# A two-layer graph network on one Trainium2 core: square roots ahead of a clearing, scratch laid out anew, attention logits on GpSimd

## The chip, the cores and the metric

The kernel runs on one core of one Trainium2 chip. The metric is the device time of one execution in microseconds (us). A core has TensorE (PE in the profile), VectorE (DVE), ScalarE (ACT), GpSimd (POOL) and SyncE (SP, here a queue for transfers only). They run unsynchronized and wait for each other on semaphores.

## What is computed

3125 nodes with 1024 features and 50000 edges sorted by target (`dst`). Layer 0 is graph attention with 4 heads of 256 columns, layer 1 a weighted graph convolution. Only this part of layer 0 matters here:

```python
xp = (x @ W).reshape(N, H, C)
e = leaky_relu(a_src[src] + a_dst[dst], 0.2)        # the logits, one per edge and head
m = segment_max(e, dst)
ee = exp(e - m[dst])
out = segment_sum(xp[src] * ee, dst) / segment_sum(ee, dst)
```

Layer 1 scales each node's row by `fsrc = 1 / sqrt(deg_out * w_out)` before its own sum over edges. Both layers end in a bias, a ReLU, a residual and a layer norm.

## The kernel before, in words

The edges are cut into blocks of 128 (one edge per partition), the targets into 49 windows of 64 nodes. A "visit" is one block against one window; there are 440. Every per-edge quantity is a tile of 128 partitions by 450 columns (one per visit), times 4 heads: 1800 columns.

The program is written by hand, one block per engine; each engine runs its own list in order, and `then(...)` on VectorE makes the next instruction wait for the one before. The parts in order of time:

1. **Index work** and the scores of every node (until about 121 us).
2. **The projection**, 25 steps (until 541 us). In step n TensorE computes 128 rows of `x @ W` (L588), then spreads the scores to edges and counts degrees with small products (L597 to L607). VectorE prepares the one-hot tiles for these (L1007 to L1019, which wait for a broadcast from DRAM by SyncE's queue) and takes the results (L1025 to L1032, `spread_taken`). Before, VectorE's 25 steps are a loop of 5 passes with 5 steps in each, whose operand offsets are computed in registers. GpSimd meanwhile fetches scores of source nodes with 296 indirect transfers (L465).
3. **The softmax stretch** (about 542 to 612 us). TensorE turns the source scores (L622, `as_turned`). VectorE multiplies the segment breaks `brk` by a large number (L1045) and reduces them (L1048), makes the histogram sums (L1052 to L1058, `factors_in`), waits for ScalarE's square root of them (L763, `factors_out`), makes `fsrc` (L1061, L1062), runs 32 maximum scans within blocks (L1069), copies the ends of the scans to `tip` (L1078, `first_scan`), computes the logits `e` (L1082, L1083), and waits for TensorE to turn `tip` and `rst` (L627, L628, `carry_turned`). Then come the scans across blocks (L1087 to L1090), 32 more scans, the maxima and `e - m` (L1111), ScalarE's exponential (L766), and the products for the nodes' own edges (L1114).
4. **The first edge loop** `edge_loop(0)`: 440 visits. GpSimd fetches 128 rows of `xp` (L472, 512 KB) into a ring of 8 slots, TensorE multiplies them with one-hot tiles made by VectorE (L1129, L1138), and VectorE adds the product to the window's part of the tile `sums` (L1153), at column 522 times the window's number.
5. **The node stretch**, the second edge loop and the final norm.

`sums` (26100 columns) doubles as scratch for all of parts 1 to 3: `take(n)` hands out its columns in order. Everything that is still read in the softmax stretch was taken first, columns 0 to `late` = 13526; the rest is dead after part 2. All 26100 columns must be zero before the first L1153. Before, ScalarE clears from `late` on (L760) as soon as `spread_taken` and `histo_done` allow, ahead of the square root; at the end VectorE clears the lower half of the rest (L1120) and ScalarE the upper half (L770).

## Time and profile before

| | |
|---|---|
| time, median of 3 executions | 2358.51 us (2358.5 to 2361.65) |
| the profiled execution | 2357.44 us, span 2355.6 us |
| TensorE busy | 1819.3 us, 77% |
| VectorE busy | 1443.4 us, 61% |
| GpSimd busy | 1342.5 us, 57% |
| ScalarE busy | 242.6 us, 10% |
| projection stage | about 150 to 541 us |
| softmax stretch | 541.99 to 611.6 us |
| first edge loop | 611.6 to 1234.5 us |

The profile is one execution; its positions are microseconds from the start of the span. Time 2357.44 less span 2355.6 leaves 1.84 us that lie around the span. The busy shares are means over stages with different limits.

### The profile page before, as it was taken

What the parts mean: (1) busy time and instruction counts of PE and PEld (TensorE: products, weight loads), DVE (VectorE), ACT (ScalarE), POOL (GpSimd) and SP (SyncE); (2) the same over time, 40 slices, a digit from 0 to 9 for tenths busy, and PEclk for the clock granted to TensorE, in tenths of its full rate; (3) what the DMA queues carried; (4) which work ended last, traced back from release to release, by engine and by line L of the source; (5) the groups of instructions that cost most, each with busy time, mean ns of one, the idle gap of its engine ahead of it and who ended that gap; (6) DMA issues with size and microseconds to landing.
All of it is one profiled execution on the core that took longest, in us unless ns stands there. A gap on an engine that the chain in (4) does not pass through costs nothing.

```text
span 2355.6 us, 33058 instructions
## 1 busy us (share of the span) xinstructions
PE 1819.3 (77%) x9816; PEld 941.6 (40%) x9816; DVE 1443.4 (61%) x3055; ACT 242.6 (10%) x413; POOL 1342.5 (57%) x1244
## 2 busy tenths in 40 slices
PE   1979999993577777777777999998777777777510
PEld 0744554552455655655553444443111112121110
DVE  7265555557877777777775333331666666666697
ACT  0010000002100000000003333331000000000033
POOL 2067777771477777777762222222777777777400
PEclk9979999996799999999997999999999999999855
DMA  4714333423499999999985444443999999999886
GB/s 147 236 30 106 106 97 90 120 57 151 160 336 333 329 333 323 335 325 328 340 306 148 140 141 140 143 136 127 352 359 356 357 356 356 346 356 350 292 225 167
DMA packets 191488, 555.57 MB, mean 236 GB/s; under 512 B 46530, under 2 KB 49730, under 8 KB 191340
## 3 DMA queue, kind: packets, MB, share of 16 engines
q0 software_dynamic: 136576, 413.57, 49.7%
q1 hardware_dynamic: 46508, 121.84, 17.4%
q10 hardware_dynamic: 8256, 18.40, 2.1%
q8 instruction: 66, 1.08, 0.2%
q14 instruction: 82, 0.67, 0.1%
HBM read 550.55 MB, written 52.43 MB: 256 GB/s over the span
## 4 chain that ended last, share of the span: by engine, by line
PE 44%; DMA 25%; DVE 10%; issue 10%; POOL 9%; ACT 1%; POOLq 0%; DVEq 0%; SPq 0%; ACTq 0%
PE psum L700 14%; PE psum L588 14%; DMA rows<-y_rows,row_index 12%; DMA rows<-xp_rows,row_index 12%; POOL rows L472 8%; PE psum L653 5%; PE psum L660 4%; PE psum L548 2%; DVE vals L1213 1%; DVE rows L1278 1%; DVE sums L1069 1%; DVE sums L909 1%; PE psum L690 1%; PE psum L607 1%; PE psum L597 1%
## 5 line engine op out<-in xcount | busy, mean ns | idle before, releaser
L1153 DVE TENSOR_TENSOR sums<-sums,psum 128x522 f32 (+1 forms) x880 | 609.0, 692 | 381.5 <-PE psum L660 210.0
L472 POOL DMA_INDIRECT rows<-xp_rows,row_index x440 | 488.9, 1111 | 213.9 <-issue 99.4
L653 PE MATMUL psum<-rows,hots 128*64 128x256 f32 x3520 | 474.1, 394 | 156.8 <-DMA rows<-xp_rows,row_index 114.4
L660 PE MATMUL psum<-rows,hots 128*64 128x512 f32 x1760 | 459.5, 614 | 133.6 <-DMA rows<-y_rows,row_index 125.5
L472 POOL DMA_INDIRECT rows<-y_rows,row_index x440 | 445.0, 1011 | 136.8 <-issue 94.8
L465 POOL DMA_INDIRECT sums<-source_scores,row_index x296 | 310.7, 1050 | 172.7 <-issue 89.9
L700 PE MATMUL psum<-Wt,hots 128*128 128x512 f32 x800 | 355.2, 598 | 0.0
L588 PE MATMUL psum<-Wt,rows 128*128 128x512 f32 x800 | 352.1, 598 | 0.0
L653 PEld LDWEIGHTS psum<-rows,hots 128*64 128x64 f32 x3520 | 263.1, 138 | 213.1 <-issue 117.5
L660 PEld LDWEIGHTS psum<-rows,hots 128*64 128x64 f32 x1760 | 110.5, 136 | 482.5 <-DVE sums L1153 244.6
L588 PEld LDWEIGHTS psum<-Wt,rows 128*128 128x128 f32 x800 | 151.4, 192 | 181.2 <-issue 181.2
L489 POOL TENSOR_TENSOR rows<-rows,vals 128x1024 f32<-128x1024 f32 x25 | 58.9, 2356 | 279.8 <-ACT rows L785 279.8
L700 PEld LDWEIGHTS psum<-Wt,hots 128*128 128x128 f32 x800 | 149.3, 191 | 170.0 <-issue 170.0
L656 PEld LDWEIGHTS psum<-vals,hots 128*64 128x64 f32 x880 | 122.1, 139 | 59.1 <-issue 2.7
L1138 DVE TENSOR_TENSOR hots<-hots,vals 128x1024 f32<-128x1024 f32 x110 | 134.2, 1220 | 0.0
L1224 DVE TENSOR_TENSOR vals<-vals,psum 128x2 f32<-128x2 f32 x50 | 7.6, 153 | 205.0 <-PE psum L681 205.0
L681 PE MATMUL psum<-vals 128*128 128x4 f32 x100 | 22.3, 293 | 118.9 <-DVE vals L1216 118.9
L1129 DVE TENSOR_TENSOR hots<-iota_f,relT 128x256 f32<-128x256 f32 x220 | 92.3, 420 | 32.1 <-POOL sums L493 32.0
L656 PE MATMUL psum<-vals,hots 128*64 128x10 f32 x880 | 102.9, 190 | 0.0
L790 ACT ACTIVATE vals<-vals 128x2 f32<-128x2 f32 x50 | 10.1, 203 | 732.7 <-DVE vals L1226 732.7
L797 ACT ACTIVATE rows<-rows,vals 128x512 f32<-128x512 f32 x100 | 75.8, 807 | 31.2 <-DVE vals L1234 31.2
L1011 DVE TENSOR_SCALAR sums<-sums 128x128 bf16<-128x128 bf16 x450 | 76.8, 275 | 0.0
(214 smaller groups left out, 1150.4 us busy)
## 6 DMA issues: line engine op xcount, KB each, us to landing
rows<-x_pairs SPq DMA_DIRECT2D x50, 512.0 KB, 5.5
rows<-xT SPq DMA_DIRECT2D x40, 512.0 KB, 4.2
xp_rows<-rows ACTq DMA_DIRECT2D x25, 512.0 KB, 4.9
rows<-xp_rows SPq DMA_DIRECT2D x50, 256.0 KB, 4.8
x_pairs<-rows SPq DMA_DIRECT2D x25, 512.0 KB, 3.0
y_rows<-sums SPq DMA_DIRECT2D x25, 512.0 KB, 2.6
out<-rows SPq DMA_DIRECT2D x48, 256.0 KB, 3.3
Wt<-W SPq DMA_DIRECT2D x2, 4096.0 KB, 15.4
```

What stands on the lines that cost most here:

```text
L465: gp.indirect_dma_start(asT3[:, u, :], None, as_dram, bass.IndirectOffsetOnAxis(ap=row_index[:, u:u + 1], axis=0), bounds_check=NP - 1, oo ...
L472: gp.indirect_dma_start(row_ring[u % RING], None, table, bass.IndirectOffsetOnAxis(ap=row_index[:, u:u + 1], axis=0), bounds_check=NP - 1, ...
L588: ins = pe.matmul(bank[XP_BANKS[b % 2][c]][:, :], xT_ring[b][:, k, :], Wt[:, k, c * 512:(c + 1) * 512], start=(k == 0), stop=(k == KT - 1))
L653: pe.matmul(psum[f * WIN:(f + 1) * WIN, 2 * b, c * C:(c + 1) * C], hot_slots[:, slot, h * WIN:(h + 1) * WIN], row_ring[k][:, h * C:(h + 1) ...
L656: ins = pe.matmul(psum[0:WIN, 2 * b + 1, 0:NV], hot_slots[:, slot, H * WIN:], valv[:, u, :], start=True, stop=True)
L660: ins = pe.matmul(psum[f * WIN:(f + 1) * WIN, 2 * b, :], hot_slots[:, slot, 0:WIN], row_ring[k][:, f * 512:(f + 1) * 512], start=True, sto ...
L700: ins = pe.matmul(psum[:, 2 * b + c, :], x1T[b][:, k, :], Wt[:, k, c * 512:(c + 1) * 512], start=(k == 0), stop=(k == KT - 1))
L797: ins = a.activation(to[:, w * 512:(w + 1) * 512], source[:, w * 512:(w + 1) * 512], ACT.Identity, bias=shifted[b][:, w:w + 1], scale=rate ...
L1011: v.tensor_scalar(lo_hot[slot][:, u * P:(u + 1) * P], iota_b, lo_f[:, bass.ds(u0 + u, 1)], None, ALU.is_equal)
L1129: order.inc(v.tensor_tensor(hot, iota_f[:, 0:WIN].unsqueeze(1).broadcast_to([P, BATCH, WIN]), relT[:, u:u + BATCH].unsqueeze(2).broadcast_ ...
L1138: ins = v.tensor_tensor(hot_slots[:, at:at + BATCH, 0:H * WIN].rearrange("p s (h d) -> p s h d", h=H), hot.unsqueeze(2).broadcast_to([P, B ...
L1153: v.tensor_tensor(to, to, psum_flat[:, at:at + wide], ALU.add).then_inc(s[f"sums_taken{layer}"], 1)
```

## The change

Line numbers in the text are those of the kernel before, unless it says "after".

- `hist_f` (the histogram sums) leaves the scratch for a tile of its own.
- The scratch that is still read in the softmax stretch is taken last instead of first: it now begins at column `live` = 12202, and columns 0 to 12202 are dead after part 2.
- ScalarE takes the square root first, then clears columns 0 to 12202, then does the exponential, then clears columns 12202 to 26100 (13898 columns). VectorE's own clearing (L1120) is gone. VectorE enters the edge loop when the first clearing is done (`sums_zero0` 1) and waits for the second at visit 20.
- The two instructions that make `fsrc` move behind the first edge loop.
- The logits `e` move from VectorE (two instructions) to GpSimd (four), between its score fetches and its row fetches. VectorE waits for them at L1111.
- VectorE's 25 steps are written out; the breaks and their reductions (L1045, L1048) stand behind step 3 of them. The copy and the memset into `valv` (L1042, L1043) stand where the logits stood.

```diff
 (GpSimd, between the score fetches and gather_rows(0))
+            logits = asT3[:, 0:SPREAD, :]
+            below = logits_less.rearrange("p (u h) -> p u h", h=H)
+            eng.wait_ge(s["as_turned"], G)
+            eng.wait_ge(s["spread_taken"], 1 + NT)
...
+            gp.tensor_tensor(logits, logits, adT[:, :, H:2 * H], ALU.add).then_inc(s["logits_added"], 1)
+            eng.wait_ge(s["logits_added"], 1)
+            gp.tensor_scalar(below, logits, 0.0, SLOPE, ALU.min, ALU.mult).then_inc(s["logits_below"], 1)
+            eng.wait_ge(s["logits_below"], 1)
+            gp.tensor_scalar(logits, logits, 0.0, None, ALU.max).then_inc(s["logits_above"], 1)
+            eng.wait_ge(s["logits_above"], 1)
+            gp.tensor_tensor(logits, logits, below, ALU.add).then_inc(s["logits_ready"], 1)
 (ScalarE)
+            eng.wait_ge(s["factors_in"], 1)
+            a.activation(hist_f[:, 0:2 * NT], hist_f[:, 0:2 * NT], ACT.Sqrt).then_inc(s["factors_out"], 1)
             eng.wait_ge(s["spread_taken"], 1 + NT)
             eng.wait_ge(s["histo_done"], 1)
-            a.copy(sums[:, late:], zero1[:, :].broadcast_to([P, 2 * NT * CELL - late]))
-            eng.wait_ge(s["factors_in"], 1)
-            a.activation(hist_f[:, 0:2 * NT], hist_f[:, 0:2 * NT], ACT.Sqrt).then_inc(s["factors_out"], 1)
+            a.copy(sums[:, 0:live], zero1[:, :].broadcast_to([P, live])).then_inc(s["sums_zero0"], 1)
...
             eng.wait_ge(s["scratch_used"], 1)
-            a.copy(sums[:, late // 2:late], zero1[:, :].broadcast_to([P, late - late // 2])).then_inc(s["sums_zero0"], 1)
+            a.copy(sums[:, live:], zero1[:, :].broadcast_to([P, 2 * NT * CELL - live])).then_inc(s["sums_zero0"], 1)
 (VectorE)
-            with eng.Fori(0, NT // 5) as i:
-                order.enter(i, 15)
-                for b in range(5):
-                    spread_step(i, b)
-                order.leave(NT // 5)
+            for n in range(NT):
+                spread_step(n // 5, n % 5)
+                if n == 3:
+                    then(v.tensor_scalar(brk_flat, brk_flat, -BIG, None, ALU.mult))
+                    for side in range(2):
+                        for h in range(H):
+                            v.tensor_reduce(rst[:, side, :, h], pen[:, side], AX.X, ALU.min)
...
-            eng.wait_ge(s["factors_out"], 1)
-            then(v.tensor_tensor(hist_f[:, 2 * NT:3 * NT], hist_f[:, 0:NT], hist_f[:, NT:2 * NT], ALU.mult))
-            then(v.reciprocal(fsrc[:, :], hist_f[:, 2 * NT:3 * NT]))
...
+            v.tensor_copy(valv[:, :, 2 * H], wT[:, :])
+            v.memset(valv[:, :, NV - 1], 1.0)
             e = asT3[:, 0:SPREAD, :]
-            then(v.tensor_tensor(e, e, adT[:, :, H:2 * H], ALU.add))
-            v.scalar_tensor_tensor(e, e, SLOPE, e, ALU.mult, ALU.max)
...
+            eng.wait_ge(s["logits_ready"], 1)
             v.tensor_tensor(adT[:, :, 0:H], e, mm, ALU.subtract).then_inc(s["exp_in"], 1)
...
+            eng.sem_inc(s["scratch_used"], 1)
             eng.wait_ge(s["exp_out"], 1)
-            eng.sem_inc(s["values_ready"], 1)
-            eng.sem_inc(s["scratch_used"], 1)
-            then(v.memset(sums[:, 0:late // 2], 0.0))
             eng.wait_ge(s["sums_zero0"], 1)
 (take_sums, visit u)
+                if layer == 0 and u == live // CELL // BATCH * BATCH:
+                    eng.wait_ge(s["sums_zero0"], 2)
```

**VectorE, softmax stretch.** The names are the tiles an instruction writes and reads (`sums` is the scratch). Before, from the first histogram instruction to the copy for the scans across blocks:

```order
L1052 TENSOR_SCALAR sums<-psum 128x25
L1053 TENSOR_SCALAR sums<-psum 128x25
L1054 COPY sums<-psum 128x25
L1056 TENSOR_TENSOR sums<-sums,psum 128x25 x2
L1058 TENSOR_TENSOR sums<-sums 128x25
L1061 TENSOR_TENSOR sums<-sums 128x25
L1062 RECIPROCAL fsrc<-sums 128x25
L1069 SCALAR_TENSOR_TENSOR sums<-sums,psum 128x128 x32
L1078 COPY sums<-sums 128x16 x2
L1082 TENSOR_TENSOR sums<-sums 128x1800
L1083 SCALAR_TENSOR_TENSOR sums<-sums 128x1800
L1087 COPY sums<-psum 4x512 x2
```

After, from the last reduction of step 24 to the same copy:

```order
L1046 TENSOR_REDUCE sums<-psum 128x144
L1061 TENSOR_SCALAR hist_f<-psum 128x25
L1062 TENSOR_SCALAR hist_f<-psum 128x25
L1063 COPY hist_f<-psum 128x25
L1065 TENSOR_TENSOR hist_f<-hist_f,psum 128x25 x2
L1067 TENSOR_TENSOR hist_f<-hist_f 128x25
L1073 SCALAR_TENSOR_TENSOR sums<-sums,psum 128x128 x32
L1082 COPY sums<-sums 128x16 x2
L1085 COPY vals<-wT 128x450
L1086 MEMSET vals 128x450
L1091 COPY sums<-psum 4x512 x2
L1093 SCALAR_TENSOR_TENSOR sums<-sums,psum 4x512
```

The histogram now follows the last step at once, `fsrc` is gone from here, and the copy and memset of `valv` stand where the two logits instructions stood.

**GpSimd.** Before, around the change (`rows` is the ring of fetched rows):

```order
L458 DMA sums<-w_blocks,sums 128x128
L465 DMA sums<-source_scores,row_index 128x4 x296
L472 DMA rows<-xp_rows,row_index 128x1024 x440
L489 TENSOR_TENSOR rows<-rows,vals 128x1024 x6
L493 COPY sums<-zero 128x1044
```

After:

```order
L458 DMA sums<-w_blocks,sums 128x128
L465 DMA sums<-source_scores,row_index 128x4 x296
L483 TENSOR_TENSOR sums<-sums 128x1800
L485 TENSOR_SCALAR hots<-sums 128x1800
L487 TENSOR_SCALAR sums<-sums 128x1800
L489 TENSOR_TENSOR sums<-sums,hots 128x1800
L472 DMA rows<-xp_rows,row_index 128x1024 x440
```

Four instructions of 1800 columns now stand ahead of all 440 row fetches.

**ScalarE.** Before, around the clearings:

```order
L760 COPY sums<-zero 128x12574
L763 ACT_TABLE_LOAD
L763 ACTIVATE sums<-sums 128x50
L766 ACT_TABLE_LOAD
L766 ACTIVATE vals<-sums 128x450x4
L770 COPY sums<-zero 128x6763
```

After:

```order
L773 ACT_TABLE_LOAD
L773 ACTIVATE hist_f<-hist_f 128x50
L777 COPY sums<-zero 128x12202
L780 ACT_TABLE_LOAD
L780 ACTIVATE vals<-sums 128x450x4
L784 COPY sums<-zero 128x13898
```

The square root and the first clearing change places, and the last clearing grows from 6763 to 13898 columns.

## Rows read from the trace of the kernel before

**Rows 1.** The chain that ended last, softmax stretch: start us, us, what.

```profile
542.01 10.67 ACT sums L760
552.69 1.28 ACT L763
553.99 0.25 ACT sums L763
...
554.83 10.07 DVE sums L1069 x32
```

**Rows 2.** Timeline of VectorE, softmax stretch: start, busy us, what, [idle before <-releaser].

```profile
541.38 0.60 DVE L1032 TENSOR_REDUCE sums<-psum 128x432 f32 x1
542.01 0.59 DVE L1042 COPY vals<-wT 128x450 f32<-128x450 f32 x1
...
543.27 0.69 DVE L1045 TENSOR_SCALAR sums<-sums 128x1024 f32<-128x1024 f32 x1
544.00 4.84 DVE L1048 TENSOR_REDUCE sums<-sums 128x4 f32<-128x512 f32 x8
548.76 0.17 DVE L1052 TENSOR_SCALAR sums<-psum 128x25 f32<-128x25 f32 x1
...
549.83 0.18 DVE L1058 TENSOR_TENSOR sums<-sums 128x25 f32<-128x25 f32 x1
...
565.11 2.03 DVE L1082 TENSOR_TENSOR sums<-sums 128x1800 f32<-128x1800 f32 x1
...
569.12 1.27 DVE L1087 COPY sums<-psum 4x512 f32<-4x512 f32 x2
...
598.84 3.60 DVE L1114 TENSOR_TENSOR vals<-sums 128x450 f32<-128x450 f32 x4
604.17 5.69 DVE L1120 MEMSET sums<- 128x6763 f32 x1 [1.73 <-issue]
609.89 0.42 DVE L1129 TENSOR_TENSOR hots<-iota_f,relT 128x256 f32<-128x256 f32 x1
```

**Rows 3.** Timeline of TensorE, softmax stretch.

```profile
542.08 2.16 PE L622 MATMUL psum<-ident,sums 128*128 128x128 f32 x16 [1.37 <-issue]
565.25 0.37 PE L627 MATMUL psum<-ident,sums 128*4 128x128 f32 x1 [21.01 <-DVE sums L1078]
...
568.40 0.36 PE L628 MATMUL psum<-ident,sums 128*4 128x128 f32 x1
```

**Rows 4.** Timeline of ScalarE, the last clearing.

```profile
602.72 5.83 ACT L770 COPY sums<-zero 128x6763 f32<-128x6763 f32 x1 [1.95 <-DVEq L1119]
```

**Rows 5.** Timeline of VectorE, one steady step of the projection.

```profile
199.28 0.42 DVE L1007 TENSOR_SCALAR vals<-vals,visit_no 128x768 bf16<-128x768 bf16 x1 [4.84 <-DMA vals<-low_source]
...
207.92 0.85 DVE L1025 TENSOR_TENSOR vals<-psum,sums 128x300 f32<-128x300 f32 x2 [1.86 <-PE psum L602]
```

**Rows 6.** Timeline of VectorE, the first step of the projection.

```profile
152.33 3.20 DVE L1011 TENSOR_SCALAR sums<-sums 128x128 bf16<-128x128 bf16 x18
```

**Rows 7.** Timeline of VectorE, behind the first edge loop.

```profile
1236.52 0.47 DVE L1182 COPY vals<-psum 128x300 f32<-128x300 f32 x1 [0.79 <-PE psum L674]
```

**Rows 8.** Timeline of GpSimd: first, eighth and ninth row fetch.

```profile
548.84 1.00 POOL L472 DMA_INDIRECT rows<-xp_rows,row_index  x1 [23.94 <-DMA xp_rows<-rows]
...
557.97 1.00 POOL L472 DMA_INDIRECT rows<-xp_rows,row_index  x1 [0.31 <-issue]
614.51 1.00 POOL L472 DMA_INDIRECT rows<-xp_rows,row_index  x1 [55.54 <-PE psum L656]
```

**Rows 9.** Groups of instructions, GpSimd: busy us, mean ns | idle before.

```profile
L489 POOL TENSOR_TENSOR rows<-rows,vals 128x1024 f32<-128x1024 f32 x25 | 58.9, 2356 | 279.8 <-ACT rows L785 279.8
```

**Rows 10.** Timeline of all engines, node stretch: VectorE beside a GpSimd copy.

```profile
1318.26 1.05 POOL L493 COPY sums<-zero 128x1044 f32<-128x1044 f32 x1
1318.40 0.16 DVE L1224 TENSOR_TENSOR vals<-vals,psum 128x2 f32<-128x2 f32 x1 [9.22 <-PE psum L681]
1318.59 0.74 DVE L1225 TENSOR_TENSOR vals<-vals 128x2 f32<-128x2 f32 x1
```

More of the change, by code:

```diff
@@ L117, in gnn_kernel @@
         zero1 = sb("zero1", [P, 1])
+        hist_f = sb("hist_f", [P, 4 * NT])
         Wt = Wt_all[:, :].rearrange("p (k n) -> p k n", k=KT)
@@ L188, in take3 @@
             return take(a * b).rearrange("p (a b) -> p a b", a=a)
-        ad_flat = take(SPREAD * 2 * H)
-        adT = ad_flat.rearrange("p (u k) -> p u k", k=2 * H)
-        att = ad_flat[:, 0:2 * H * C].rearrange("p (h c) -> p h c", c=C)
-        dump = ad_flat[:, 2 * H * C:2 * H * C + 4 * C]
-        brk = take(2 * G * EB).rearrange("p (a g e) -> p a g e", a=2, g=G)
-        lastT = take(VPAD)
-        asT = take(VPAD * H)
-        seg = take(2 * H * G * EB).rearrange("p (a h g e) -> p a h g e", a=2, h=H, g=G)
-        tip = take(2 * G * H).rearrange("p (a g h) -> p a g h", a=2, g=G)
-        rst = take(2 * G * H).rearrange("p (a g h) -> p a g h", a=2, g=G)
-        rst_flat, carry_flat = take(2 * VPAD), take(2 * (VPAD + 1))
-        rst_h = rst_flat.rearrange("p (a u) -> p a u", a=2)
-        carry = carry_flat.rearrange("p (a u) -> p a u", a=2)
-        seed = take(2 * G * H).rearrange("p (a g h) -> p a g h", a=2, g=G)
-        hist_f = take(4 * NT)
-        late = place[0]
         wa = take3(KT, 2 * H)
@@ L242, in gnn_kernel @@
         near_tab = near_tab.bitcast(BF16)
+        live = place[0]
+        ad_flat = take(SPREAD * 2 * H)
+        adT = ad_flat.rearrange("p (u k) -> p u k", k=2 * H)
+        att = ad_flat[:, 0:2 * H * C].rearrange("p (h c) -> p h c", c=C)
+        dump = ad_flat[:, 2 * H * C:2 * H * C + 4 * C]
+        brk = take(2 * G * EB).rearrange("p (a g e) -> p a g e", a=2, g=G)
+        lastT = take(VPAD)
+        asT = take(VPAD * H)
+        seg = take(2 * H * G * EB).rearrange("p (a h g e) -> p a h g e", a=2, h=H, g=G)
+        tip = take(2 * G * H).rearrange("p (a g h) -> p a g h", a=2, g=G)
+        rst = take(2 * G * H).rearrange("p (a g h) -> p a g h", a=2, g=G)
+        rst_flat, carry_flat = take(2 * VPAD), take(2 * (VPAD + 1))
+        rst_h = rst_flat.rearrange("p (a u) -> p a u", a=2)
+        carry = carry_flat.rearrange("p (a u) -> p a u", a=2)
+        seed = take(2 * G * H).rearrange("p (a g h) -> p a g h", a=2, g=G)
         near_tab6 = near_tab.rearrange("p (n m q t k) -> p n m q t k", n=NT, m=HALF, q=2, t=3)
@@ L267, in gnn_kernel @@
         last = lastT
+        logits_less = cut(hots, 0, SPREAD * H)
         lo_w = PICK * P // 2
@@ L475, in gather_rows @@
                         .then_inc(s[f"rows_in{u % RING}"], 16)
+            logits = asT3[:, 0:SPREAD, :]
+            below = logits_less.rearrange("p (u h) -> p u h", h=H)
+            eng.wait_ge(s["as_turned"], G)
+            eng.wait_ge(s["spread_taken"], 1 + NT)
+            for g in range(G):
+                eng.wait_ge(s[f"scores_got{g}"], 16 * sum(u // P == g for u in fetched))
+            gp.tensor_tensor(logits, logits, adT[:, :, H:2 * H], ALU.add).then_inc(s["logits_added"], 1)
[5 more added lines that the diff above has]
+            gp.tensor_tensor(logits, logits, below, ALU.add).then_inc(s["logits_ready"], 1)
             eng.wait_ge(s["ring_cleared"], 1)
@@ L1034, in spread_step @@
                     .then_inc(s["spread_taken"], 1)
-            with eng.Fori(0, NT // 5) as i:
-                order.enter(i, 15)
-                for b in range(5):
-                    spread_step(i, b)
-                order.leave(NT // 5)
-            eng.wait_ge(s["spread_taken"], 1 + NT)
-            v.tensor_copy(valv[:, :, 2 * H], wT[:, :])
-            v.memset(valv[:, :, NV - 1], 1.0)
-            then(v.tensor_scalar(brk_flat, brk_flat, -BIG, None, ALU.mult))
-            for side in range(2):
-                for h in range(H):
-                    v.tensor_reduce(rst[:, side, :, h], pen[:, side], AX.X, ALU.min)
+            for n in range(NT):
[5 more added lines that the diff above has]
+                            v.tensor_reduce(rst[:, side, :, h], pen[:, side], AX.X, ALU.min)
+            eng.wait_ge(s["spread_taken"], 1 + NT)
             eng.wait_ge(s["histo_done"], 1)
@@ L1178, in _ @@
             ins.then_inc(s["columns_ready"], 1)
+            eng.wait_ge(s["factors_out"], 1)
+            then(v.tensor_tensor(hist_f[:, 2 * NT:3 * NT], hist_f[:, 0:NT], hist_f[:, NT:2 * NT], ALU.mult))
+            then(v.reciprocal(fsrc[:, :], hist_f[:, 2 * NT:3 * NT]))
             for f in range(2):
```

4 lines of the change are left out of this document (2 added, 2 removed).

## The prediction

> **What bounds the kernel now.** I read the chain that ended last first. Up to 541 us it is TensorE's projection; in the first edge loop it is made of row fetches; neither is touched but for VectorE's steps. Between them it leaves TensorE: [rows 1] show ScalarE's clearing of 12574 columns (10.67 us), then the table load and the square root (1.28 + 0.25), then VectorE's scans. So the square root waits behind a clearing that nobody needs yet, and VectorE waits for the root. The timeline of VectorE [rows 2] shows the rest: from L1032's end (541.98) until the edge loop's first one-hot tile (609.89) it is never idle except for that wait (550.01 to 554.26) and 1.73 us ahead of its memset. The stretch is one chain on VectorE, so whatever leaves it there moves the start of the edge loop one for one, if nothing else is late. The edge loop itself hangs on GpSimd's fetches: eight are in the ring beforehand, issued from 548.84 to 558.97, and the ninth follows the first visit at 614.51 [rows 8]. An earlier first visit moves all that follows.
>
> **The change part by part.**
>
> *1. Breaks, reductions and root out of the way of the scans.* Before, the scans start at 554.83 [rows 1]. After, the histogram follows L1032's end at 541.98 + 0.05. It takes 1.25 us (548.76 to 550.01 [rows 2]), so it ends at 543.3. The scans of group 0 need TensorE's first four turned tiles: 16 take 2.16 us from 542.08 [rows 3], so the four are ready at about 542.7 and all at 544.24, always ahead of VectorE, which spends 2.5 us on a group's eight scans (10.07 / 4). Scans start at 543.3: **11.5 us gained**. The root now comes at 543.3 + 1.3 + 0.25 and nobody waits for it; the clearing of 12202 columns ends near 544.9 + 12202 x 10.67/12574 = 555.3, and its first reader is the edge loop, 35 us later.
>
> *2. The breaks in step 3 (L1045, L1048).* They cost 543.27 to 548.84 = 5.5 us on VectorE. In a steady step VectorE is idle 4.84 us for a broadcast and 1.86 us for TensorE [rows 5], with a period of 15.8 us. Behind step 3 (taken at 207.92, done at 210.2) they end at 215.8; the broadcast for step 4 lands at 199.28 + 15.8 = 215.1. VectorE is 0.7 us late against 1.86 us of slack: **0**. If that cover were gone it would be 5.5.
>
> *3. Steps written out.* The registers for offsets and the loop's branches go. Where TensorE leads, nothing. In step 0 TensorE waits for VectorE: 18 small instructions take 3.20 us [rows 6], 0.18 us apiece, each with a register instruction. Between 0 and 1 us can go; I take **0.5**. Behind step 24 the path has about 0.1 more.
>
> *4. Logits off VectorE.* They took 565.11 to 569.2. Little of it is gained, since TensorE turns `tip` and `rst` in the same time: 565.25 to 568.76 [rows 3]. L1087 could start at 568.8 rather than 569.12: **0.3 us**. The copy and memset of `valv`, which come in there, take 1.26 us (542.01 to 543.27 [rows 2]) and fit below the 3.5.
>
> *5. The end.* Before, VectorE's products end at 602.44 and L1129 starts at 609.89. After, it can start at about 602.55, since the exponential has ended by then (it started at 598.96 in the trace and is 1.8 us long): **7.3 us gained**. ScalarE then clears 13898 columns in 13898/6763 x 5.83 = 12.0 us [rows 4], 2 us after the signal, so it is done 14 us after the products end. Visit 20 comes later: 4 us to the first L1153 and at least 0.98 us for each of 20 visits, some 24 us. Wait at visit 20: **0**, with 10 us to spare. A clearing twice as slow would cost 2 us.
>
> *6. `fsrc` behind the loop.* About 0.55 us, ahead of L1182, which waits 0.79 us for TensorE [rows 7]: **0**.
>
> *7. GpSimd.* It starts at 544.3, when the last tile is turned. A two-input instruction of 1024 columns takes 2.356 us [rows 9], so 1800 columns take 4.1. The two with one input do not occur before; below they are at least 1.82 us (the copy of 1044 columns in 1.05 [rows 10], scaled), above no more than the two-input row, 4.1. The four end between 556.4 and 561. The row fetches then start 8 to 12 us later than before, and eight take 10.1 us (548.84 to 558.97), so the ring is full by 572. The loop now wants it at about 592: **0**. VectorE wants the logits at about 577: 0.
>
> *8. What GpSimd does to VectorE.* This is the cost I take seriously. [rows 10]: while GpSimd copies (until 1319.31), VectorE's L1224, one operand in SBUF and one in PSUM, takes its usual 0.16 us, but L1225, two operands in SBUF, takes 0.74 and ends just behind the copy. So some VectorE instructions wait out a running GpSimd instruction. The scans are of L1224's kind (SBUF and PSUM), which leaves them free. The instructions in question are the two copies to `tip`, due at 543.3 + 10.07 = 553.4, and the copy into `valv` behind them: SBUF to SBUF with one input, a kind that no row shows beside GpSimd. L1045, also one input and in SBUF, does 1024 columns in 0.69 us where L1082 does 1800 in 2.03, so such an instruction moves about two columns in the time of one, which makes a use of both inputs' paths likely. If they are held: with 1.8 us for the one-input instructions, the fourth runs from 552.3 to 556.4 and `tip` is 3.0 us late. With 2.5 us, `tip` is 0.2 late, the fourth runs until 558, the `valv` copy and memset end at 559.3 where TensorE's turning was done at 557.4: 2.1 together. With 4.1 us, 3.4 and 1.7: 5.1. If they are not held: 0. I take **2.5 us lost**, by the likeness to L1225, and keep 0 to 5.
>
> The Trainium skill ("SBUF — State Buffer", section "Who interferes with whom") says that a VectorE copy in a two-port mode and a GpSimd instruction exclude each other for the whole instruction, and that an instruction with two SBUF inputs waits only for a GpSimd instruction that reads SBUF. The trace agrees on the second with its 0.74 us; no run here shows the first yet. By that rule the sum loses 2 to 5 us in this place, without it nothing.
>
> **The sum.** 11.5 + 0.5 + 0.1 + 0.3 + 7.3 - 2.5 = 17.2 us. The profiled execution, 2357.44 us (span 2355.6 and 1.84 around it), would take 2340.2; the median of the runs lies 1.07 above it, so **2341.3 us**.
>
> **The rivals.**
>
> *A. VectorE's copies are not held by GpSimd.* Gain 19.7, time 2338.8. For it: the copies to `tip` have 16 columns at strides, and none of that kind is seen waiting. Against it: [rows 10]. Chance 0.22.
>
> *B. GpSimd is slower than its rows, or the scans are held too.* If each of the four instructions blocked the scans, VectorE would lose most of 12 to 17 us between 544.3 and 561, and the gain falls to some 5: 2353. Against it: L1224 was not held. A milder form, one more instruction held or slower strided operands on GpSimd, gives 6 to 9 us lost and 2345 to 2348. Chance 0.12 together.
>
> *C. The head start is given back in the edge loop*, whose 440 fetches run at a pace of 1.4 us that depends on how fetches, TensorE and VectorE fall together. A shift changes that falling together but has no reason to lengthen it; I allow it 2 us each way within every case, and 0.04 for a loss of over 12 us.
>
> *D. Slower than before.* One mechanism: GpSimd's four instructions reach far past their rows, because the first reads `adT` in runs of 4 columns at stride 8. The ninth fetch was issued at 614.51; eight fetches before it take 10.5 us, so the first must be issued by 604 for the end not to move. That is (604 - 544.3)/4 = 14.9 us an instruction, 3.6 times the 4.1 of [rows 9]. At 20 us each it would be 20 us slower, about 2379. The waiting queue is GpSimd's own, and behind it the ring, TensorE and VectorE. Nothing in the rows points there: chance 0.02.
>
> *E. The forecast*, copies held once or twice, 1.5 to 5 us lost: 0.60.
>
> **How the numbers follow.** The forecast alone is 2338.5 to 2344. Rival A ends at 2338.8, and unknown sizes in parts 3 and 8 and the loop's 2 us carry it to 2336.5; B's mild form reaches 2348, of which I take the nearer half. The range 2336.5 to 2346.5 leaves out B's worse half, C, D and the tail of a run like the 2361.65 among three: below 0.2. A change of 0.2% is 4.7 us, about what a measurement of this kernel tells from none. E, A and nearly all of B and C are gains above it: faster 0.95, within 0.2% 0.03, slower 0.02.
>
> **What the profile after would show.** Scans start 1.3 us behind the last reduction, not 12.8. The copies to `tip` start or end late, with a GpSimd instruction ending at that moment. L1087's successor waits for TensorE, or for the `valv` copy. The first one-hot tile comes 0.1 us behind the products. No wait at visit 20; the ring is full before the loop. TensorE's step 4 is as long as the others. The prediction would be wrong if the scans stretched beside GpSimd (mean over 0.33 us), if step 4 or 5 of the projection showed TensorE idle, or if the loop from first to last visit changed by over 3 us.

## The result: 25 us faster where 17 were forecast

| | before | after |
|---|---|---|
| median of the runs | 2358.89 us (2358.5 to 2361.65, 4 runs) | 2333.38 us (2330.5 to 2340.25, 4 runs) |
| ratio of after to before | | 0.9894, 95% interval 0.987 to 0.9918 |
| profiled execution | 2357.44 us, span 2355.6 | 2335.05 us, span 2332.9 |

The forecast was 2341.3 us, 2336.5 to 2346.5. The change gained in the forecast direction, but 8 us more than forecast and below the range. Two later comparisons (e2 and e12, each beside runs of the kernel before on its own chip) gave 0.9893 (0.9872 to 0.9914) and 0.9883 (0.9856 to 0.991), the first against 23 runs of the kernel before with a median of 2360.99 us. Between the medians the gain is 24.1 to 27.5 us, and 17.2 is not in any of the three intervals (it would be a ratio of 0.9927).

The stages of the two profiled executions in us, from VectorE's timeline ("addition" is the addition into `sums`, L1153 before, L1157 after):

| stretch | before | after | difference |
|---|---|---|---|
| start to the first edge loop's first addition | 613.88 | 596.05 | -17.8 |
| its first to its last addition | 619.9 | 619.7 | -0.1 |
| node stretch, to the second loop's first addition | 406.8 | 408.6 | +1.8 |
| second edge loop, first to last addition | 581.3 | 574.5 | -6.7 |
| the rest | 133.8 | 133.9 | +0.2 |

The stretch that the change is about gave 17.8 us against 17.2 forecast. Of the rest, these two executions show 6.7 us in the second edge loop, in which the change touches nothing, and none in the first. They differ by 22.7 us in all, 3 us less than the medians of the runs do.

**The profile after, softmax stretch.** VectorE's timeline, to be held against [rows 2]:

```profile
541.41 0.60 DVE L1046 TENSOR_REDUCE sums<-psum 128x144 f32<-128x432 f32 x1
542.05 0.18 DVE L1061 TENSOR_SCALAR hist_f<-psum 128x25 f32<-128x25 f32 x1
...
543.13 0.19 DVE L1067 TENSOR_TENSOR hist_f<-hist_f 128x25 f32<-128x25 f32 x1
543.46 10.06 DVE L1073 TENSOR_TENSOR_SCAN sums<-sums,psum 128x128 f32<-128x128 f32 x32
553.56 1.30 DVE L1082 COPY sums<-sums 128x16 f32<-128x16 f32 x2
553.74 1.54 DVE L1085 COPY vals<-wT 128x450 f32<-128x450 f32 x1
555.59 0.43 DVE L1086 MEMSET vals<- 128x450 f32 x1 [0.31 <-issue]
558.53 1.28 DVE L1091 COPY sums<-psum 4x512 f32<-4x512 f32 x2 [2.51 <-PE psum L642]
...
588.26 3.60 DVE L1119 TENSOR_TENSOR vals<-sums 128x450 f32<-128x450 f32 x4
592.07 0.42 DVE L1131 TENSOR_TENSOR hots<-iota_f,relT 128x256 f32<-128x256 f32 x1 [0.21 <-DVE vals L1119]
```

The scans start at 543.46 instead of 554.83 and keep their 10.06 us, although GpSimd computes beside them. The two copies to `tip` take 1.30 us; undisturbed they take 0.26 (e7). The one-hot tile follows the products at once. GpSimd in the same stretch:

```profile
544.38 4.06 POOL L483 TENSOR_TENSOR sums<-sums 128x1800 f32<-128x1800 f32 x1 [17.82 <-PE psum L636]
548.53 6.28 POOL L485 TENSOR_SCALAR hots<-sums 128x1800 f32<-128x1800 f32 x1
554.89 4.87 POOL L487 TENSOR_SCALAR sums<-sums 128x1800 f32<-128x1800 f32 x1
559.84 3.37 POOL L489 TENSOR_TENSOR sums<-sums,hots 128x1800 f32<-128x1800 f32 x1
563.37 1.10 POOL L472 DMA_INDIRECT rows<-xp_rows,row_index  x1 [0.15 <-issue]
...
572.54 0.99 POOL L472 DMA_INDIRECT rows<-xp_rows,row_index  x1 [0.30 <-issue]
596.69 0.99 POOL L472 DMA_INDIRECT rows<-xp_rows,row_index  x1 [23.16 <-PE psum L670]
```

The copies to `tip` end at 554.86, 0.05 us behind L485's end (554.81): they were held by it. The ring is full at 573.5, 19 us before the loop wants it. ScalarE's second clearing ends at 603.78, 19 us ahead of the addition of visit 20 (623.10):

```profile
592.00 11.78 ACT L784 COPY sums<-zero 128x13898 f32<-128x13898 f32 x1 [1.76 <-DVEq L1121]
```

In step 3 of the projection the moved reductions fill the time in which VectorE used to wait for its broadcast ([rows 5] show the wait of 4.84 us one step earlier), and the next step starts 0.4 us behind its broadcast (landed at 215.29, started at 215.69). TensorE loses nothing by it: its results for L1039 are taken at 192.33, 208.12 and 223.92, 15.8 us apart as before:

```profile
208.12 0.85 DVE L1039 TENSOR_TENSOR vals<-psum,sums 128x300 f32<-128x300 f32 x2 [1.51 <-PE psum L616]
...
210.21 0.68 DVE L1053 TENSOR_SCALAR sums<-sums 128x1024 f32<-128x1024 f32 x1
210.93 4.84 DVE L1056 TENSOR_REDUCE sums<-sums 128x4 f32<-128x512 f32 x8
215.69 0.41 DVE L1021 TENSOR_SCALAR vals<-vals,visit_no 128x768 bf16<-128x768 bf16 x1
```

**Where the other 8 us are.** GpSimd issues a fetch right behind the one before whenever a slot of the ring is free. Most of these fetches have a distance, start to start, that hardly varies: in before 1.306 us in both edge loops (a quarter of them at or below 1.305, the shortest 1.299), in after 1.295 (1.294 and 1.290). The distances here and below are medians over the fetches of a loop that follow each other, worked out from the trace's records. The score fetches show it best in rows, in stretches in which nothing interrupts them. Before, first and last of 19:

```profile
500.25 1.01 POOL L465 DMA_INDIRECT sums<-source_scores,row_index  x1 [0.31 <-issue]
...
523.88 1.01 POOL L465 DMA_INDIRECT sums<-source_scores,row_index  x1 [0.30 <-issue]
```

23.63 us for 18 distances: 1.313. After, the first and the last of the last six:

```profile
519.06 1.00 POOL L465 DMA_INDIRECT sums<-source_scores,row_index  x1 [0.30 <-issue]
...
525.57 1.00 POOL L465 DMA_INDIRECT sums<-source_scores,row_index  x1 [0.30 <-issue]
```

6.51 us for 5 distances: 1.302. These fetches stand ahead of everything that the change adds to GpSimd. In the second edge loop the groups of instructions say the same of the duration, first before, then after:

```profile
L472 POOL DMA_INDIRECT rows<-y_rows,row_index x440 | 445.0, 1011 | 136.8 <-issue 94.8 <-PE psum L660 41.8
```

```profile
L472 POOL DMA_INDIRECT rows<-y_rows,row_index x440 | 438.5, 997 | 136.5 <-issue 93.0 <-PE psum L674 43.3
```

In the first edge loop the same groups differ far less, before and then after:

```profile
L472 POOL DMA_INDIRECT rows<-xp_rows,row_index x440 | 488.9, 1111 | 213.9 <-issue 99.4 <-PE psum L656 90.6 <-DMA xp_rows<-rows 23.9
```

```profile
L472 POOL DMA_INDIRECT rows<-xp_rows,row_index x440 | 487.9, 1109 | 158.2 <-issue 107.7 <-PE psum L670 50.5
```

There over a quarter of the fetches take longer than 1.06 us (114 before and 118 after, 1.42 and 1.43 us on average), and these cover most of what the 11 ns give in this pair of executions. About 71% of the fetches in the first loop and 93% in the second follow the one before at less than 1.33 us: 440 x (0.71 + 0.93) x 0.011 = 7.9 us, an estimate that supposes that the loops shorten by what their fetches do. With 17.8 that is 25.7, inside all three intervals. The second loop shows its share in this pair of executions (6.7 us); the first shows one only as an average over many kernels, at the end of the experiments.

### The profile page after: what moved, and what is told of

It is laid out like the page before. It is cut to its first block, busy times and chain, and to the rows that moved or that the text cites. A ratio compares the mean times of both kernels' runs of the same rounds, so it can differ in the third digit from the quotient of the medians.

```text
span 2332.9 us, 32321 instructions
## 1 busy us (share of the span) xinstructions
PE 1812.6 (78%) x9816; PEld 939.2 (40%) x9816; DVE 1436.9 (62%) x3052; ACT 248.1 (11%) x413; POOL 1353.9 (58%) x1248
## 3 DMA queue, kind: packets, MB, share of 16 engines
q1 hardware_dynamic: 46508, 121.84, 17.8%
## 4 chain that ended last, share of the span: by engine, by line
PE 43%; DMA 24%; issue 12%; DVE 10%; POOL 9%; ACT 0%; POOLq 0%; DVEq 0%; SPq 0%; ACTq 0%
PE psum L714 14%; PE psum L602 14%; DMA rows<-xp_rows,row_index 12%; DMA rows<-y_rows,row_index 12%; POOL rows L472 9%; PE psum L667 4%; PE psum L674 4%; PE psum L562 2%; DVE vals L1222 1%; DVE rows L1287 1%; DVE sums L1073 1%; DVE sums L923 1%; PE psum L704 1%; PE psum L621 1%; PE psum L611 1%
## 5 line engine op out<-in xcount | busy, mean ns | idle before, releaser
L1157 DVE TENSOR_TENSOR sums<-sums,psum 128x522 f32 (+1 forms) x880 | 608.7, 692 | 374.9 <-PE psum L674 202.8
L667 PE MATMUL psum<-rows,hots 128*64 128x256 f32 x3520 | 469.1, 391 | 154.4 <-DMA rows<-xp_rows,row_index 118.0
L472 POOL DMA_INDIRECT rows<-y_rows,row_index x440 | 438.5, 997 | 136.5 <-issue 93.0
L695 PEld LDWEIGHTS psum<-vals 128*128 128x128 f32 x100 | 22.3, 256 | 135.7 <-DVE vals L1225 101.4
```

The source lines that it names most:

```text
L472: gp.indirect_dma_start(row_ring[u % RING], None, table, bass.IndirectOffsetOnAxis(ap=row_index[:, u:u + 1], axis=0), bounds_check=NP - 1, ...
L667: pe.matmul(psum[f * WIN:(f + 1) * WIN, 2 * b, c * C:(c + 1) * C], hot_slots[:, slot, h * WIN:(h + 1) * WIN], row_ring[k][:, h * C:(h + 1) ...
L1157: v.tensor_tensor(to, to, psum_flat[:, at:at + wide], ALU.add).then_inc(s[f"sums_taken{layer}"], 1)
```

## Experiments

Theories: **C**, the second loop just differs from run to run; **S**, some part of the change shortens it. After the first four runs S split into where the 11 ns come from: **L** layout in on-chip memory, **N** semaphore numbers, **G** GpSimd's added instructions. Ratios are against the kernel before, run on the same chip; both edge loops are measured from their first to their last addition. A time given for one run alone says little, as e1 shows.

| run | time or ratio | first one-hot tile | distance of row fetches, loop 1 / loop 2 | loop 1 / loop 2, us |
|---|---|---|---|---|
| before | 2358.89 | 609.9 | 1.306 / 1.306 | 619.9 / 581.3 |
| after | 0.9894 | 592.1 | 1.295 / 1.295 | 619.7 / 574.5 |
| e1 before again | 1.0006 (0.9989 to 1.0023) | 611.1 | 1.306 / 1.306 | 626.7 / 580.5 |
| e2 after again | 0.9893 (0.9872 to 0.9914) | 593.3 | 1.295 / 1.295 | 624.8 / 577.1 |
| e3 after, loop and breaks back | 0.9912 (0.9892 to 0.9932) | 600.3 | 1.295 / 1.295 | 619.2 / 577.0 |
| e4 before, written out | 1.0007 (0.9993 to 1.0021) | 610.1 | 1.306 / 1.306 | 629.7 / 582.1 |
| e5 `hist_f` tile only | one run, 2357.41 | 609.7 | 1.306 / 1.306 | 620.3 / 578.9 |
| e6 semaphores only | one run, 2367.36 | 610.6 | 1.308 / 1.306 | 629.1 / 580.4 |
| e7 after, logits on VectorE | 0.9931 (0.991 to 0.9953) | 593.9 | 1.306 / 1.306 | 624.7 / 582.8 |
| e8 before, logits on GpSimd | one run, 2356.44 | 610.1 | 1.297 / 1.296 | 621.7 / 576.5 |
| e9 tiny tensor_scalar ahead | 0.9979 (0.9961 to 0.9996) | 610.4 | 1.295 / 1.303 | 626.9 / 578.3 |
| e10 tiny tensor_tensor ahead | one run, 2355.9 | 611.2 | 1.295 / 1.295 | 622.8 / 574.3 |
| e11 logits on VectorE, tiny tensor_scalar | 0.9916 (0.989 to 0.9942) | 592.3 | 1.296 / 1.303 | 620.4 / 579.1 |
| e12 after, third time | 0.9883 (0.9856 to 0.991) | 592.3 | 1.295 / 1.295 | 618.7 / 576.9 |
| e13 tiny tensor_tensor at the end | one run, 2370.09 | 611.2 | 1.306 / 1.306 | 628.5 / 582.4 |
| e14 one semaphore increment ahead | one run, 2361.18 | 608.5 | 1.306 / 1.306 | 627.5 / 579.2 |
| e15 two tiny tensor_tensor ahead | one run, 2350.89 | 611.0 | 1.295 / 1.295 | 618.3 / 575.9 |
| e16 after, tiny tensor_tensor ahead | 0.99 (0.9871 to 0.9929) | 593.1 | 1.295 / 1.295 | 618.7 / 578.3 |
| e17 tiny tensor_tensor between fetches | one run, 2364.24 | 609.7 | 1.306 / 1.306 | 626.5 / 581.4 |
| e18 the same behind loop 1 | one run, 2361.63 | 611.8 | 1.306 / 1.306 | 624.5 / 579.6 |

**e1 and e2, both kernels again, unchanged.**

> The kernel before, unchanged. The second edge loop took 581.27 us from its first to its last addition into sums in the profile of before and 574.54 in the profile after, and nothing in it was changed. Theory C (chance: this loop's length differs from run to run): here it lies anywhere in 570 to 590, and differs by over 2 us from 581.3. Theory S (something of the change shortens it): it is 581 within 2 us, and the time is 2358 to 2362.

> The changed kernel, unchanged. Theory C: the second edge loop is anywhere in 570 to 590, the runs spread over some 10 us, and the gain over many runs comes to the 18 us that the stretch ahead of the first edge loop gained (2341). Theory S: the loop is 574.5 within 2 us and the gain stays at 22 to 26 us (2333 to 2337).

The second loop came out at 580.5 us in before, as S expected, and at 577.1 in after, half a microsecond above its 574.5 within 2. The 23 runs of the kernel before spread from 2349.3 to 2367.74 us and e1's own reach 2371.2, much wider than the three that stood ahead of the prediction; in the profiles it is the first edge loop that varies most (620 to 630 us). The gain held: 24.1 us between the medians, 20.3 to 30.2 by the interval, where C expected 18. So C alone does not explain it.

**e3, written-out steps and moved breaks undone in after; e4, the writing-out alone in before.**

```diff
 (e3, from after)
-            for n in range(NT):
-                spread_step(n // 5, n % 5)
-                if n == 3:
-                    ... breaks and reductions
+            with eng.Fori(0, NT // 5) as i:
+                ...
+            eng.wait_ge(s["spread_taken"], 1 + NT)
+            ... breaks and reductions
 (e4, from before)
-            with eng.Fori(0, NT // 5) as i:
-                order.enter(i, 15)
-                for b in range(5):
-                    spread_step(i, b)
-                order.leave(NT // 5)
+            for n in range(NT):
+                spread_step(n // 5, n % 5)
```

> After, but VectorE's 25 steps are a loop of five passes again, and the breaks and their reductions stand behind it as before: two edits of the change undone. The breaks and reductions cost 5.5 us on the chain (row of before: 543.27 to 548.84), so by both theories the first one-hot tile comes 5.6 us later than after. Theory S, if it is the written-out program that shortens the second edge loop: that loop is 581 again and the time is 2358.9 - 12 = 2347. Theory C: 5.6 us slower than the mean of after, whatever the loop in this profile.

> Before, with VectorE's 25 steps written out and nothing else: one part of the change alone. Prediction's part 3: 0.1 to 1 us faster, 2358. Theory S (written-out program shortens the second edge loop): 5 to 8 us faster, 2352, and that loop 574 in the profile. Theory C: the same as before within 2 us.

e4 moved nothing that can be measured, in time or in the fetches. e3's one-hot tile came 600.27 - 541.62 = 58.65 us behind the last reduction, against 50.06 in after: 8.6 us instead of the 5.6 expected. The rest is a new hold, in the timelines of VectorE and GpSimd in e3:

```profile
547.78 0.40 DVE L1067 TENSOR_TENSOR hist_f<-hist_f,psum 128x25 f32<-128x25 f32 x2
548.12 6.28 POOL L485 TENSOR_SCALAR hots<-sums 128x1800 f32<-128x1800 f32 x1
548.21 4.26 DVE L1069 TENSOR_TENSOR hist_f<-hist_f 128x25 f32<-128x25 f32 x1
552.63 10.07 DVE L1075 TENSOR_TENSOR_SCAN sums<-sums,psum 128x128 f32<-128x128 f32 x32 [0.15 <-DVE hist_f L1069]
```

L1069 (two operands in SBUF, 0.18 us alone) waited 4.1 us beside a GpSimd tensor_scalar that ran from 548.12 to 554.40; the scan behind it, with one operand in PSUM, ran freely beside the same instruction. So moving the breaks ahead was worth 8.6 us to the first one-hot tile, 5.5 of them its own cost and 4.1 for getting the histogram's last sum out of GpSimd's way, less the 1.0 for which GpSimd holds the copies to `tip` in after and not in e3. The times do not resolve it: between the medians e3 is 3.8 us slower than e2 (2340.69 and 2336.89), and the intervals of the ratios overlap.

**e5 and e6, tile and semaphores alone.**

```diff
 (e5 and e6, from before)
+        hist_f = sb("hist_f", [P, 4 * NT])                 # e5
-        hist_f = take(4 * NT)                              # e5
+        take(4 * NT)                                       # e5
+ logits_added logits_below logits_above logits_ready      # e6, in the list of semaphores
- values_ready                                             # e6
```

> Found in the profiles so far: GpSimd's row fetches, issued back to back, come every 1.306 us in the three kernels built on before, and every 1.295 us in the three built on after (score fetches 1.313 and 1.302), 880 of them in the two edge loops. Which part of the change makes the 11 ns? This kernel is before with hist_f in a tile of its own (its scratch columns left unused) and nothing else. Theory L (what lies where in the on-chip memory): spacing 1.295, second edge loop 575 to 577. Theories G and N: 1.306 and 580 to 582.

> Before, with the change's semaphores (four names more, one less, so that the numbers of all that come later move by three) and nothing else. Theory N (numbers of semaphores): spacing 1.295 us, second edge loop 575 to 577. Theories L and G: 1.306 us and 580 to 582.

Both kept 1.306 us (e6 1.308 in the first loop). N is out, and L as far as the tile goes; the rest of the new layout is in e7.

**e7, after with the logits on VectorE; e8, before with them on GpSimd.**

```diff
 (e7, from after; e8 is the same edit the other way round, from before, with its scratch tile and its four semaphores)
-            gp.tensor_tensor(logits, logits, adT[:, :, H:2 * H], ALU.add)...
-            ... the other three and their waits
+            then(v.tensor_tensor(e, e, adT[:, :, H:2 * H], ALU.add))
+            v.scalar_tensor_tensor(e, e, SLOPE, e, ALU.mult, ALU.max)
```

> After, with the logits back on VectorE and no arithmetic on GpSimd ahead of the row fetches; semaphores, tiles and scratch as in after. Theory G (GpSimd's added instructions make its fetches faster): spacing 1.306 us again. Theories L and N: 1.295. The price of the logits on VectorE by the rows of after: 4.1 us, and 1.3 for the copy and memset behind them, against TensorE's 3.6 and the 1.04 us for which the copies to tip were held: first one-hot tile 0.8 us later than in after.

> Before, with the logits moved to GpSimd (and their four semaphores) and nothing else of the change. GpSimd's four instructions end near 562, before VectorE's copies to tip at 565, so nothing is held: first one-hot tile 0.3 us earlier than before. The third instruction, which took 4.87 us in after beside VectorE's copies, shows its price alone: 4.5 us. Spacing of the row fetches: 1.295 us by theories G and N, 1.306 by L.

The pace went with the logits' instructions both ways: 1.306 us in e7, which keeps all of the new layout, and 1.297 in e8, which has none of it. So L is out too. From the last reduction to the one-hot tile e7 took 593.89 - 543.42 = 50.5 us, 0.4 more than after (0.8 expected): moving the logits is worth half a microsecond on the chain that it shortens, and the rest of what e7 lost against after comes with the pace of the fetches. That rest is 9 to 11 us by the ratios (0.9931 against 0.9883 to 0.9894), whose intervals overlap slightly. e7's copies to `tip` took 0.26 us, so the hold in after is 1.04 us. e8's first one-hot tile came 67.65 us behind the last reduction against 67.91 in before, 0.3 us less, as expected. It shows L1074 held (2.94 us for 0.18):

```profile
549.91 0.40 DVE L1072 TENSOR_TENSOR sums<-sums,psum 128x25 f32<-128x25 f32 x2
550.34 2.94 DVE L1074 TENSOR_TENSOR sums<-sums 128x25 f32<-128x25 f32 x1
```

It cost nothing there, since the square root came later. GpSimd's third instruction took 4.75 us in e8, not 4.5. The hold works the other way as well, in e7's timeline of VectorE and GpSimd, which also has the copies to `tip` undisturbed:

```profile
554.96 0.26 DVE L1068 COPY sums<-sums 128x16 f32<-128x16 f32 x2
...
556.33 2.02 DVE L1074 TENSOR_TENSOR sums<-sums 128x1800 f32<-128x1800 f32 x1
556.77 2.45 POOL L472 DMA_INDIRECT rows<-xp_rows,row_index  x1 [0.30 <-issue]
558.39 2.04 DVE L1075 SCALAR_TENSOR_TENSOR sums<-sums 128x1800 f32<-128x1800 f32 x1
559.52 1.77 POOL L472 DMA_INDIRECT rows<-xp_rows,row_index  x1 [0.30 <-issue]
```

Two fetches beside VectorE's two-input instructions took 2.45 and 1.77 us instead of 1.00 (2.61 and 1.76 in e11).

**e9 and e10, one instruction of 128 x 1 elements ahead of all fetches.**

```diff
+        spare = sb("spare", [P, 1])
             eng.wait_ge(s["blocks_known"], 1)
+            gp.tensor_scalar(spare[:, :], zero1[:, :], 1.0, None, ALU.add)                  # e9
+            gp.tensor_tensor(spare[:, :], zero1[:, :], zero1[:, :], ALU.add)                # e10
```

> Before, with one GpSimd tensor_scalar of 128 x 1 elements ahead of its first fetches, into a tile that nobody reads, and nothing else. So far the row fetches come every 1.295 us in the kernels in which GpSimd has a tensor_scalar anywhere in its program, the fetches ahead of it included, and every 1.306 in all others. Theory G (a tensor_scalar in GpSimd's program is what counts, wherever it stands): 1.295 here, second edge loop 575 to 577 us, and with 11 ns for some 730 back-to-back fetches of 880 a gain of 8 us: ratio 0.9966. Theory W (it takes the logits' work or its place, not the kind of instruction): 1.306, ratio 1.000.

> The control: before, with a tensor_tensor of the same 128 x 1 elements at the same place instead. GpSimd's program has a tensor_tensor in before already. Theory G: 1.306 us and a second edge loop of 579 to 583 us. If any added instruction or the shift of the program by one instruction counts: 1.295.

One instruction that computes nothing of use made the fetches faster. e9 gained 5 us (0.9 to 9.2) over 12 runs against 17, where G expected 8; its pace, 1.295 in the first loop but only 1.303 in the second, gives 440 x (0.70 x 0.011 + 0.93 x 0.003) = 4.6. But e10, meant as a control, had 1.295 in both loops: G in the form "a tensor_scalar is what counts" fell.

**e11, an attempt at a better kernel, and e12, after once more beside it.**

```diff
 (e11, from e7)
-            v.tensor_copy(valv[:, :, 2 * H], wT[:, :])
-            v.memset(valv[:, :, NV - 1], 1.0)
 (ahead of the logits; now behind)
             eng.sem_inc(s["carry_ready"], 1)
+            v.tensor_copy(valv[:, :, 2 * H], wT[:, :])
+            v.memset(valv[:, :, NV - 1], 1.0)
 (GpSimd, ahead of the fetches)
+            gp.tensor_scalar(spare[:, :], zero1[:, :], 1.0, None, ALU.add)
```

> After, with the logits back on VectorE, the copy and memset into valv moved to the place where VectorE waits 1.17 us for TensorE anyway, and the tiny tensor_scalar on GpSimd. Theory G: 1.295 us. From the last reduction of step 24 to the first one-hot tile after took 50.02 us; here the copies to tip are not held (1.04 less), the logits take 4.1 where TensorE takes 3.6 (0.5 more): 49.4 us. Time 0.6 us below after, which only the profile can tell. Theory W: 1.306 and 8 us slower than after.

> The changed kernel once more, on the chip of the three others. Ratio 0.989 to 0.990 by theory G (18 us of the softmax stretch and 8 of the fetches, 26 of 2361); 0.9925 if the fetches' share came from something else that does not repeat.

e11's stretch was 592.33 - 542.89 = 49.4 us, as expected, 0.6 less than after. It did not beat after all the same: 0.9916 against 0.9883, with intervals that overlap. After itself came out just beyond the 0.989 to 0.990 expected. e11's second loop had e9's pace of 1.303; that is 3.3 us of it, the rest may be the spread of the loops.

**e13 to e18, where the added instruction must stand.**

```diff
 (each from before, e16 from after; X is the tiny tensor_tensor of e10)
             gather_rows(1, y_dram)
+            X                                       # e13
             eng.wait_ge(s["blocks_known"], 1)
+            eng.sem_inc(s["gp_extra"], 1)           # e14
+            X; X                                    # e15, into two columns
+            X                                       # e16
+            X                                       # e17, ahead of the wait on ring_cleared
             gather_rows(0, xp_dram)
+            X                                       # e18
```

> Before, with one GpSimd tensor_tensor of 128 x 1 elements behind the last row fetch, so that nothing added has run when the fetches run. Theory R (something must run first): spacing 1.306 us. Theory P (what the program holds or how long it is): 1.295, second edge loop 574 to 577 us.

> Before, with one more semaphore increment in GpSimd's list, ahead of its first fetches; its sequencer does it, the cores of GpSimd run nothing more. Theory P in its form 'length of the list': 1.295 us. Theory R, or theory P in its form 'what the cores of GpSimd are given': 1.306 us.

> Before, with two tensor_tensor of 128 x 1 elements ahead of the first fetches. If one added instruction shifts something off an unlucky position (e10: 1.295), two may shift it elsewhere: any spacing other than 1.295 and 1.306 would speak for a position; 1.295 for a two-valued state.

> After, with one tensor_tensor of 128 x 1 elements ahead of the first fetches. If position counts, the pace can go back to 1.306 us and the time up by 8 us to 2342; if any addition is enough, 1.295 us and the time of after, ratio 0.989.

> Before, with one tensor_tensor of 128 x 1 elements between the score fetches and the row fetches, where the change has its four. If that place is what the change owes its pace to: score fetches every 1.302 us, though they come ahead of it, row fetches 1.295, second edge loop 574 to 578 us. If it takes more of the change: 1.313 and 1.306.

> Before, with the same instruction between the first edge loop's last fetch and the node stretch's first tensor_tensor, so that the order in which kinds of instruction first run is that of before. If that order counts: 1.313 and 1.306 us. If any instruction ahead of the second loop is enough: 1.295 in that loop.

At the end of the program: nothing. One semaphore increment ahead: nothing. Two tiny ones ahead: as one. After with one more: as after. Between the score fetches and the row fetches, where the change has its four, and behind the first loop: nothing.

So the faster pace appeared in all kernels that had a tensor_tensor or a tensor_scalar ahead of GpSimd's first fetch (with the tensor_scalar, e9 and e11, in full in the first loop and only as 1.303 us in the second), and in all that had the change's four behind the score fetches, and in none of the others. It is not the chip: e1 and e4 ran at 1.306, e2 and e3 at 1.295, all four on the same one. Nor is all of GpSimd faster: the twelve fetches of the index work come every 1.38 us in all 20 kernels, its copies of 1044 columns take 1.052 to 1.055 us whatever the pace, and its tensor_tensor of 1024 columns 2.342 to 2.346 (medians). A tensor_tensor in the latter place (e17) is not enough; whether it is the tensor_scalar there, or the size or number of the four, was not tried. The score fetches of after and e8 are faster though they run ahead of the addition, so the instruction need not have run first in that execution; whether something outlasts an execution, is set when the program is loaded, or hangs on where GpSimd's instructions lie in memory, no run settled. The mechanism stays open.

The size of the effect does not: 10 kernels at 1.306 us had second loops of 578.9 to 582.8 us (mean 580.9), the 8 at 1.295 had 574.3 to 578.3 (mean 576.3), without overlap. The first loops averaged 625.7 and 621.1 (with e9 and e11 among the faster), with overlap: a difference of 4.6 us with a standard error of 1.4. Together 9 us against 7.9 worked out from the pace.

## Why the prediction was wrong

Its steps (the prediction's numbered parts) held in the softmax stretch, with steps 7 and 8 wrong in size; the sum lacked a term for the pace of the edge loops' fetches.

- *Step 1, 11.5 us:* 554.83 - 543.46 = 11.4. Root and clearing were as far off the path as stated.
- *Step 2, 0:* right, the next step started 0.4 us late and TensorE lost nothing. What was not seen is that the move also kept the histogram's last sum from being held for 4.1 us (e3).
- *Step 3, 0.5 + 0.1:* the first step took 0.2 us less, the last results 0.1. Nothing of it was left at the end of the projection (541.98 before, 542.01 after), nor in time (e4: 1.0007).
- *Step 4, 0.3:* from the end of the `tip` copies to L1087's successor 3.93 before, 3.67 after: 0.3. The `valv` copy stood behind the held ones (1.54 us for 0.57), below TensorE's turning.
- *Step 5, 7.3:* the pause behind the products fell from 7.45 us to 0.21: 7.2. The second clearing took 11.8 us (12.0 worked out) and nobody waited.
- *Step 6, 0:* L1191 of after, the old L1182, still waits 0.22 us for TensorE in e2 and e12, so the two instructions are hidden. In the profile of after the stretch up to it is 0.7 us longer for another reason: TensorE, idle for 1.94 us before its small products in both, ran them at 2.4 GHz before (granted clock 1.00) and at 1.2 GHz there (0.50).
- *Step 7, GpSimd:* the upper bound was wrong. I took the two-input row as the most that a one-input instruction can cost (4.1 us); with two operations it took 6.28, with one 4.75 to 4.87. The four ended at 563.2, not by 561; the ring was still full 19 us ahead of the loop.
- *Step 8, 2.5 lost:* the copies were held, rival A is wrong, but for 1.04 us only, because L485 with its 6.28 us happened to end there, which is luck: none of the three cases worked out has that length. It lies within the 0 to 5 kept, and the term was 1.5 us too large.
- *The sum:* 11.4 + 0.3 + 7.2 - 1.0 = 17.9, and 17.8 was measured to the first one-hot tile (609.89 - 592.07). The 11.4 is a difference of positions and has step 3 in it. The prediction had 17.2, its gain of step 3 being 0.6 too large and its loss of step 8 1.5 too large. That the two come so close is in part luck.
- *Two slips that change nothing in the sum:* VectorE was not idle for those two pauses alone; it also waited 1.16 us for TensorE ahead of L1094 (573.90), and still does after (1.17). And with 1.5 to 5 us lost the forecast alone is 2340.3 to 2343.8, not 2338.5 to 2344.

The step that failed is a term that the sum put at nothing: the length of the edge loops. The first stands under rival C, as a shift that "has no reason to lengthen" the loop and may be worth 2 us each way; the second is not mentioned. I treated the pace of the loops as given, 1.4 us a fetch, and asked only how the change moves the start of the first. It changed the pace: 880 fetches, 11 ns less for most of them, 7.9 us by the estimate and 9 by the averages over the profiles. The prediction's own sign for this, a first loop changed by over 3 us, did not show in the profile of after (0.1 us); the 6.7 us stood in the second loop, for which it had no sign. The trace of before could not show the change of pace, but it did show that the loops are chains of fetches, 880 times a duration, to which a per cent is worth more than the whole clearing that left VectorE (1% of 880 x 1.306 is 11.5 us, the clearing 7.2). The range should have been wider below for that reason, and also for the runs: three between 2358.5 and 2361.65 looked like a repeatable 3 us, and the 23 beside e1 spread over 18.

Beside step 8 the prediction names the Trainium skill ("SBUF — State Buffer", section "Who interferes with whom"): a VectorE copy in a two-port mode and a GpSimd instruction exclude each other. The trace of after agrees, with copies of 0.26 us that take 1.30 and end with L485. The section also says that a two-input VectorE instruction contends with GpSimd instructions that read SBUF and not with those that only write it. e3's 4.26 us agree. e7's fetches of 2.45 and 1.77 us beside two-input instructions show that row fetches are not exempt; which accesses of theirs are held no run shows.

## What to carry to other kernels

When a chain consists of hundreds of equal instructions, compare their duration before and after to the nanosecond, even where nothing in that stage was edited; 0.8% there was worth as much here as the largest piece but one of the reworked stage (8 us against 7.2). Ahead of moving arithmetic to GpSimd, list VectorE's instructions that will run beside it and sort them: in these traces those with one operand in PSUM ran freely, and copies within SBUF and instructions with two operands there waited. A control experiment that should do nothing is worth its run: here it overturned the reading of the run beside it.

## What the runs showed of the hardware that was not expected

- GpSimd's indirect fetches of 128 rows came every 1.306 us or every 1.295 us (1.313 or 1.302 for the small score fetches; 1.303 in the second loop of e9 and e11), depending on what else GpSimd's program holds and where; one instruction of 128 x 1 elements ahead of them switched it. The same pace came back in every repetition of a kernel (before and e1; after, e2 and e12).
- A GpSimd tensor_scalar over 128 x 1800 float32 took 6.28 us with two operations (min, then mult) and 4.75 us with one (max), more than a tensor_tensor over the same (3.4 to 4.1 us).
- A two-input VectorE instruction of 0.18 us waited up to 4.1 us beside a GpSimd tensor_scalar, and was let go 1.9 us ahead of the end of that instruction's row (e3: 552.47 and 554.40; e8: 553.28 and 555.20), where a copy waited to its very end (after: 554.86 and 554.81).
- The hold worked in the other direction too: indirect row fetches of 1.00 us took 2.45 and 1.77 us beside VectorE's two-input instructions of 128 x 1800 float32 (e7; 2.61 and 1.76 in e11).
